# Stage borders of a two-layer attention and expert kernel taken apart by batch, and two attentions run as one

## The chip, the cores and the metric

The kernel runs on one core of a Trainium2 chip. The metric is the device time of one execution in microseconds. Three runs of the kernel before took 2279.83, 2281.70 and 2283.56 us; the median is 2281.70.

## What is computed

The input is 8 batches of 512 rows of 128 values. Layer 0 and layer 1 each go "half a feed-forward stage, attention, half a feed-forward stage" (the first call of layer 1's feed-forward block brings an attention of its own). Layer norm stands before each stage. Cut to its order:

```
x = x + 0.5 * moe0(layernorm(x))                 # 8 experts, top 2, capacity 256
x = x + attn0(layernorm(x))                      # keys and values from a convolution of stride 2, not causal
x = x + 0.5 * moe0(layernorm(x))
x = x + 0.5 * ffn1(layernorm(x))                 # ffn1: hidden = h + attn1f(ln(h)), then 16 experts on ln(hidden)
x = x + attn1(layernorm(x))                      # causal
x = x + 0.5 * ffn1(layernorm(x))
```

Every attention has 16 heads of 8 values. A mixture of experts (MoE) takes the two best experts of each row by router scores, counts the rows of each expert over all batches in order, drops those over capacity, and adds the experts' results with the routing weights. So the routing of a MoE needs the scores of all batches, while layer norm, projections and attention of a batch need that batch alone. Inside ffn1 the attention normalises twice: its input is the layer norm of a layer norm.

## The kernel before

Eight stages run one after the other, each a block that all engines enter and leave together (a barrier): moe0, attn0, moe0, attn1f, moe1, attn1, attn1f, moe1. `x` and `hid` hold all rows in on-chip memory. Ahead of them is a block that loads the inputs, zeroes `y_rows` in device memory and makes masks; behind them one that stores `x`.

**Attention** works in 32 units, four groups of heads (g = 0 to 3) for each of 8 batches. A unit makes scores on PE in chunks (12 in a causal unit, 8 otherwise), takes their exponential on ACT (L381) and multiplies by the values (L290). The maxima that the exponential subtracts are made two units ahead: PE writes a tile of scores (L236, mask at L221), DVE reduces it (L480), and three banks (`RING`) let PE be at most three tiles ahead. The maxima go through a transpose (L245), a copy on ACT (L413), a split into three bf16 parts on POOL (L577 to L583) and three DMAs on SP (L658) into rows of `qa`; the first score of the next unit (L333) waits for them. `order(u)` lists what stands between the chunks of unit u: `when` gives the chunk behind which each event comes, and all engines follow the same list. For the batch after next, POOL normalises the rows in g = 0 (L591, L593), adds the output bias in g = 1 (L601), and splits q and k in g = 3 (L551 to L558). In g = 0 of the following batch SP first issues the six writes of the k parts (L640), then the DMAs of the maxima.

**Entry of an attention:** `statistics` takes bn_stats of all 32 tiles (L99), one chain for mean and variance (L108 to L115), a square root on ACT (L134), a reciprocal; then DVE normalises batch 0 and 1 (L140).

**MoE:** `statistics` over all rows, then batch by batch rows (L140, with L853 and L855 where there are weights), four transposes (L728), a copy (L821), router scores (L736) and their copy (L823), and the store of the rows (`store_rows`). Routing on DVE follows (L881 to L958), then the experts. At the end SP waits for all results in `y_rows` and issues 16 loads into `pt` (L1056, two for each batch), and DVE adds them to `x` with 64 instructions (L1002).

## Time and profile before

One execution was profiled: 2291.9 us with a span of 2290.0 us, clock 0.846 of full speed on average. It is 10.2 us above the median of the runs shown.

| part | from (us) | to (us) |
|---|---|---|
| first block; moe0 | 0; 29.6 | 23.2; 166.3 |
| first routing instruction of moe0 (L881) | 62.57 | |
| attn0 | 166.8 | 504.0 |
| moe0 | 504.3 | 641.8 |
| attn1f | 642.3 | 1000.3 |
| moe1 | 1000.7 | 1288.3 |
| attn1 | 1288.8 | 1641.7 |
| attn1f | 1642 | 1997.2 |
| moe1 | 1997.5 | 2280.4 |
| store of x | 2280.9 | 2290.0 |

| engine | busy us | share |
|---|---|---|
| PE (matmul) | 1675.2 | 73% |
| DVE | 1365.1 | 60% |
| ACT | 995.4 | 43% |
| POOL | 892.5 | 39% |

The shares are means over stages that differ: a border is worth what its own waits say.

### The profile page before, as it was taken

How to read it: one execution, taken by the hardware profiler on the slowest of the kernel's cores; microseconds unless marked ns; L12 is line 12 of the kernel's file. 1: busy time of each engine (PE TensorE's matmuls, PEld its weight loads, DVE VectorE, ACT ScalarE, POOL GpSimd, SP SyncE). 2: the span in 40 equal slices, each digit the busy share in tenths (PEclk: the TensorE clock that was granted, in tenths of full speed). 3: DMA queues.
4: the chain of work that ended last, by engine and by line, in shares of the span. 5: the costliest groups of instructions: out<-in, count | busy, mean ns of one | idle time of the engine just before them, and what ended most of it. 6: DMA issues, size and time to landing. Idle time of an engine off the chain costs nothing. (4 is left out here: it accounts for less than half of the span.)

```text
span 2290.0 us, 45359 instructions
## 1 busy us (share of the span) xinstructions
PE 1675.2 (73%) x16814; PEld 962.0 (42%) x16816; DVE 1365.1 (60%) x3061; ACT 995.4 (43%) x2086; POOL 892.5 (39%) x1404
## 2 busy tenths in 40 slices
PE   3435778764639999972887299999689999845872
PEld 2322333324415555551343055556345655433431
DVE  6555767656267777768221577777567777584213
ACT  1212656541215767730222046666537676611220
POOL 1233444310416464200776144452045554104772
PEclk9965989875858999975899579999869999957996
DMA  6142222202423232210333323232032323012434
GB/s 213 35 131 73 58 77 61 71 2 59 140 64 105 80 89 83 59 34 24 91 87 73 103 85 101 71 100 73 2 112 75 97 74 98 3 55 46 94 83 134
DMA packets 223571, 178.29 MB, mean 78 GB/s; under 512 B 32967, under 2 KB 211279, under 8 KB 222976
## 3 DMA queue, kind: packets, MB, share of 16 engines
q1 hardware_dynamic: 213120, 157.50, 24.2%
q0 software_dynamic: 10240, 17.96, 3.9%
q8 instruction: 135, 2.21, 0.4%
q14 instruction: 76, 0.62, 0.1%
HBM read 104.47 MB, written 72.35 MB: 77 GB/s over the span
## 5 line engine op out<-in xcount | busy, mean ns | idle before, releaser
L480 DVE TENSOR_REDUCE mx<-PS 128x2 f32<-128x512 f32 (+3 forms) x1408 | 784.6, 612 | 315.2 <-PE PS L221 216.8
L381 ACT ACTIVATE pt<-PS 128x512 f32<-128x512 f32 (+2 forms) x1408 | 667.2, 533 | 350.8 <-PE PS L221 253.8
L333 PE MATMUL PS<-qa,ka 51*128 51x512 bf16 (+3 forms) x1792 | 488.0, 321 | 65.0 <-DMA qa<-nm 64.7
L236 PE MATMUL PS<-ka,qa 48*128 48x256 bf16 (+3 forms) x2048 | 509.4, 312 | 20.9 <-DMA ka<-k_parts 18.5
L221 PE MATMUL PS<-mask_q,identh 64*128 64x128 bf16 (+1 forms) x3072 | 359.3, 209 | 0.0
L290 PE MATMUL PS<-pt,vs 128*32 128x512 f32 (+3 forms) x3584 | 346.4, 479 | 0.7 <-ACT pt L381 0.7
L221 PE MATMUL PS<-mask_k,identh 64*128 64x64 bf16 (+1 forms) x3072 | 343.0, 203 | 0.0
L1015 POOL DMA_INDIRECT pt<-xn_rows,idx x160 | 165.4, 1034 | 418.5 <-DVE idx L945 269.8
L221 PEld LDWEIGHTS PS<-mask_k,identh 64*128 64x128 bf16 x3072 | 269.9, 96 | 53.1 <-issue 2.7
L221 PEld LDWEIGHTS PS<-mask_q,identh 64*128 64x128 bf16 x3072 | 278.4, 98 | 30.3 <-issue 11.5
L333 PEld LDWEIGHTS PS<-qa,ka 51*128 51x128 bf16 x1792 | 166.8, 94 | 295.3 <-issue 119.6
L577 POOL CAST nm<-nm 16x128 bf16<-16x128 f32 x128 | 36.2, 283 | 638.6 <-ACT nm L413 637.1
L839 ACT ACTIVATE pt<-PS,f1b 128x512 f32<-128x512 f32 x128 | 88.0, 687 | 318.5 <-PE PS L785 318.5
L236 PEld LDWEIGHTS PS<-ka,qa 48*128 48x128 bf16 x2048 | 174.6, 96 | 44.2 <-DMA ka<-k_parts 25.1
L795 PE MATMUL PS<-pt 128*128 128x512 f32 (+1 forms) x384 | 159.5, 562 | 0.0
L785 PE MATMUL PS<-pt 128*128 128x512 f32 (+1 forms) x384 | 153.6, 545 | 2.9 <-DVE pt L971 2.9
L254 PE MATMUL PS<-ident,xa 128*128 128x128 f32 x128 | 23.9, 317 | 149.5 <-DVE xa L140 138.1
L290 PEld LDWEIGHTS PS<-pt,vs 128*32 128x32 f32 x3584 | 81.2, 109 | 88.4 <-issue 32.6
L785 PEld LDWEIGHTS PS<-pt 128*128 128x128 f32 x384 | 76.8, 201 | 71.3 <-issue 62.7
L977 DVE COPY qa<-PS 128x512 f32<-128x512 f32 (+1 forms) x48 | 28.9, 603 | 120.1 <-PE PS L795 120.1
L795 PEld LDWEIGHTS PS<-pt 128*128 128x128 f32 x384 | 75.4, 207 | 56.7 <-issue 53.8
L1002 DVE SCALAR_TENSOR_TENSOR x<-pt,rv,x 128x128 f32<-128x128 f32 x256 | 72.9, 348 | 43.8 <-DMA pt<-y_rows 41.7
(201 smaller groups left out, 2307.2 us busy)
## 6 DMA issues: line engine op xcount, KB each, us to landing
pt<-in_f_w SPq DMA_DIRECT2D x96, 256.0 KB, 3.3
q_parts<-parts SPq DMA_DIRECT2D x192, 128.0 KB, 2.4
qa<-q_parts SPq DMA_DIRECT2D x256, 96.0 KB, 2.3
k_parts<-parts SPq DMA_DIRECT2D x144, 128.0 KB, 2.4
ka<-k_parts SPq DMA_DIRECT2D x192, 96.0 KB, 2.4
pt<-y_rows SPq DMA_DIRECT2D x64, 256.0 KB, 5.2
xn_rows<-xn SPq DMA_DIRECT2D x32, 256.0 KB, 2.3
qa<-nm SPq DMA_DIRECT2D x384, 4.0 KB
```

The costliest lines, as they stand in the source:

```text
L221: mm = pe.matmul(PS[:, bank, col + lo:col + hi], k.identh[half * HALF:(half + 1) * HALF, j, :], table[half * HALF:(half + 1) * HALF, j, lo ...
L236: mm = pe.matmul(PS[:, bank, i * n:(i + 1) * n], k.qa[rows, b % 2, g, h // 2, qb * P:(qb + 1) * P], k.ka[rows, b % 2, g, h // 2, 0:n], sta ...
L290: mm = pe.matmul(PS[32 * h:32 * h + 32, O_BANK, q0:S], k.vs[:, g, kb, h, :], k.pt[:, u % 2, at[c] + i * n:at[c] + (i + 1) * n], start=(kb ...
L333: mm = pe.matmul(PS[:, bank, i * n:(i + 1) * n], k.ka[rows, b % 2, g, h // 2, kb * P:(kb + 1) * P], k.qa[rows, b % 2, g, h // 2, q0:S], st ...
L381: nc.scalar.activation(k.pt[:, u % 2, at[c]:at[c] + len(heads) * n], PS[:, SC_BANK + c % RING, 0:len(heads) * n], ACT.Exp, scale=SCORE_SCA ...
L480: nc.vector.tensor_reduce(out, PS[:, MX_BANK + t % RING, 0:len(heads) * n] .rearrange("p (h n) -> p h n", n=n), AX.X, ALU.max).then_inc(s. ...
L577: pool.tensor_copy(hi, full).then_inc(s.nm_hi.h, 1)
L785: pe.matmul(PS[:, H_BANK + f, 0:capacity], k.w1[:, par, f * P:(f + 1) * P], k.xeT[:, par, 0:capacity], start=True, stop=True).then_inc(s.h ...
L795: mm = pe.matmul(PS[:, YT_BANK, 0:capacity], k.w2[:, par, f, :], k.hT[:, par, f, 0:capacity], start=(f == 0), stop=(f == FC - 1))
L839: nc.scalar.activation(k.hT[:, e % 2, f, 0:capacity], PS[:, H_BANK + f, 0:capacity], GELU, bias=w.b1[:, e * FC + f:e * FC + f + 1]).then_i ...
L1002: ins = nc.vector.scalar_tensor_tensor(dst[:, t * P:(t + 1) * P], k.rows_back[:, c, t, :], k.rv[:, 4 + c, t:t + 1], dst[:, t * P:(t + 1) * P],
L1015: pool.indirect_dma_start(k.xe[e % RING_E][:, t, :], None, k.xn_dram[:, :], bass.IndirectOffsetOnAxis(k.idx[:, 0, n:n + 1], 0), bounds_che ...
```

## The change

In the program the change does this:

- **Entry of attention.** The results of the experts are added batch by batch in the attention that follows (`combine`, events `cmb0`, `cmb1`); the loads now go into `xn` and `hid`. Statistics are taken for one batch at a time (`moments`), and the inverse root is a chain of eight small DVE instructions (`inverse_root`), with no ACT. Batches 0 to 3 are entered ahead of the first unit, batch b + 3 during batch b: `cmb` in g = 0, `moments` and `root` in g = 1, `root2` (the second normalisation) in g = 3.
- **Exit of attention.** Statistics of the rows for the next MoE follow one batch behind (`f_moments`, `f_root`, g = 2), POOL makes the rows (`next_rows`), PE and ACT transpose and score them two batches behind (`f_T`, `f_l`), SP stores them. Only the last batches are left for the end. The MoE starts at its routing.
- **Two attentions in one block.** attn1 and the attn1f behind it are one run of 64 units. Only attentions whose next stage is a MoE have the exit work, here in the last eight batches (`FIRST`).
- **First and last block.** The loads of x are one for each batch; weights are loaded from ACT's queue; DVE makes statistics and rows of each batch as it lands, ahead of its memsets. At the end results are added and stored batch by batch.

What a MoE computes between routing and its 16 loads is unchanged.

```diff
-def statistics(nc, k, dve, src, twice):
...
+def inverse_root(nc, chain, y, a, t):
+    bits = y.bitcast(I32)
+    chain.link(nc.vector.tensor_scalar(bits, a.bitcast(I32), 1, None, ALU.logical_shift_right))
+    chain.link(nc.vector.tensor_scalar(bits, bits, -1.0, float(ROOT_SEED), ALU.mult, ALU.add))
+    for factor, offset in ROOT_STEPS:
+        chain.link(nc.vector.tensor_tensor(t, y, y, ALU.mult))
+        chain.link(nc.vector.scalar_tensor_tensor(t, t, -factor, a, ALU.mult, ALU.mult))
+        last = nc.vector.scalar_tensor_tensor(y, t, factor * offset, y, ALU.add, ALU.mult)
...
+def moments(nc, k, chain, src, i):
...
+        ins = nc.vector.bn_stats(st[:, t, :], src[:, n * P:(n + 1) * P])
...
+        ins = nc.vector.bn_aggr(k.mv[:, i * TB + t, :], st[:, t, :])
...
+def second_deviation(nc, k, chain, i):
+    r, t, second = k.rstd[:, columns(i)], k.tmp[:, :], k.rstd2[:, columns(i)]
+    chain.link(nc.vector.tensor_tensor(t, r, r, ALU.mult))
+    chain.link(nc.vector.tensor_tensor(t, t, k.mv[:, columns(i), 1], ALU.mult))
+    chain.link(nc.vector.tensor_scalar(k.dev[:, :], t, EPS, None, ALU.add))
+    chain.link(inverse_root(nc, chain, second, k.dev[:, :], t))
+    return nc.vector.tensor_tensor(second, second, r, ALU.mult)
...
+def front_rows(eng, k, w, src, i):
+    s = k.sig
+    rows = k.xn[:, i * S:(i + 1) * S]
+    ins = normalise(eng, k, src, i, k.rstd, lambda t: rows[:, t * P:(t + 1) * P])
+    if w.ln_w is not None:
+        ins.then_inc(s.ga_step.h, 1)
+        ins = scale_rows(eng, k, w, s.ga_step, rows, i)
+    ins.then_inc(s.gx_ready.h, 1)
...
+def combine(nc, k, dve, dst, i, c):
+    if c == 0:
+        dve.wait_ge(*s.gathered[i].at(16 * 2))
...
+        ins = nc.vector.scalar_tensor_tensor(dst[:, t * P:(t + 1) * P], k.rows_back(c, t), k.rv[:, 4 + c, t:t + 1],
+                                             dst[:, t * P:(t + 1) * P], ALU.mult, ALU.add)
...
-def attention(nc, k, w, src, dst, causal, twice=False):
+def attention(nc, k, segments, front, E):
+    NB = B * len(segments)
+    U = 4 * NB
+    FIRST = NB - B
+    EARLY = 4
...
-                "q": 11, "v": 11, "out": 11, "value1": 11}
+                "q": 11, "v": 11, "out": 11, "value1": 11, "cmb0": 3, "cmb1": 9, "moments": 3, "root": 9, "root2": 5,
+                "f_moments": 4, "f_root": 9, "f_T": 8, "f_l": 11}
...
-                "q": 7, "v": 7, "out": 7}
+                "q": 7, "v": 7, "out": 7, "cmb0": 2, "cmb1": 6, "moments": 2, "root": 6, "root2": 4,
+                "f_moments": 3, "f_root": 6, "f_T": 5, "f_l": 7}
...
+        late_entry = b >= 1 and EARLY <= b + 3 < NB
+        if late_entry and g == 0 and b + 3 < B:
+            events += [("cmb0", b + 3), ("cmb1", b + 3)]
+        if late_entry and g == 1:
+            events += [("moments", b + 3), ("root", b + 3)]
+        if late_entry and g == 3 and seg(b + 3).twice:
+            events += [("root2", b + 3)]
+        if g == 2 and b - 1 >= FIRST:
+            events += [("f_moments", b - 1), ("f_root", b - 1)]
+        if g == 1 and b - 2 >= FIRST:
+            events += [("f_T", b - 2)]
+        if g == 3 and b - 2 >= FIRST:
+            events += [("f_l", b - 2)]
...
-            statistics(nc, k, dve, src, twice)
+            enter(0)
             norm(0)
+            enter(1)
...
+            for b in range(2, EARLY):
+                enter(b)
...
+            for name in ("f_moments", "f_root"):
+                front_statistics(name, NB - 1)
...
+            front_rows(nc.vector, k, front, segments[-1].dst, B - 1)
...
+            def next_rows(b):
+                pool.wait_ge(*s.fs_ready.at(b - FIRST + 1))
+                front_rows(pool, k, front, segments[-1].dst, b - FIRST)
...
+                if g == 2 and b - 1 >= FIRST:
+                    next_rows(b - 1)
...
+                if g == 2 and b - 2 >= FIRST:
+                    store_rows(sp, k, b - 2 - FIRST)
...
-        for stage in STAGES:
...
+        experts0()
+        attention(nc, k, [entry0], ffn0, 8)
+        experts0()
+        attention(nc, k, [entry1f], ffn1, 16)
+        experts1()
+        attention(nc, k, [entry1, entry1f], ffn1, 16)
+        experts1()
...
+                for i in range(B):
+                    for c in range(2):
+                        combine(nc, k, dve, x, i, c)
...
+                for i in range(B):
+                    sp.wait_ge(*k.sig.combined.at(2 * i + 2))
+                    sp.dma_start(out[i].rearrange("(t p) c -> p t c", p=P),
+                                 x[:, i * S:(i + 1) * S].rearrange("p (t c) -> p t c", c=C)).then_inc(s_out, 16)
```

DVE at the start of attn0. Before, from the end of the loop over bn_stats (L99) to the rows of batch 0:

```order
L103 COMPARE_AND_BRANCH
L108 TENSOR_TENSOR mean<-st 128x32
L109 TENSOR_TENSOR dev<-st 128x32
L110 TENSOR_TENSOR rstd<-st 128x32
L112 TENSOR_SCALAR mean<-mean 128x32
L113 TENSOR_TENSOR dev<-dev 128x32
L115 SCALAR_TENSOR_TENSOR dev<-dev,rstd 128x32
L117 RECIPROCAL rstd<-std 128x32
L140 TENSOR_SCALAR xa<-x,mean,rstd 128x128 x4
```

After, the first instructions in the block:

```order
L232 SCALAR_TENSOR_TENSOR x<-xn,rv,x 128x128 x4
L232 SCALAR_TENSOR_TENSOR x<-hid,rv,x 128x128 x4
L131 BN_STATS st<-x 128x6 x4
L134 BN_AGGR mv<-st 128x2 x4
L136 TENSOR_SCALAR dev<-mv 128x4
L115 TENSOR_SCALAR rstd<-dev 128x4
L116 TENSOR_SCALAR rstd<-rstd 128x4
L118 TENSOR_TENSOR tmp<-rstd 128x4
L119 SCALAR_TENSOR_TENSOR tmp<-tmp,dev 128x4
L120 SCALAR_TENSOR_TENSOR rstd<-tmp,rstd 128x4
```

The sums and statistics of one batch (`128x4`) have taken the place of one chain over all tiles (`128x32`), which came behind all 64 additions.

DVE in the attn1f of its own block, group g = 3 of batch 1 (`mx` are the maximum tiles, `ctx` the output of a unit). Before:

```order
L480 TENSOR_REDUCE mx<-PS 128x1 x6
L488 RECIPROCAL rec<-PS 128x16
L492 TENSOR_TENSOR ctx<-PS,rec 128x4x32
L480 TENSOR_REDUCE mx<-PS 128x1 x2
L480 TENSOR_REDUCE mx<-PS 128x2 x4
```

After:

```order
L669 TENSOR_TENSOR ctx<-PS,rec 128x4x32
L147 TENSOR_TENSOR tmp<-rstd 128x4
L148 TENSOR_TENSOR tmp<-tmp,mv 128x4
L149 TENSOR_SCALAR dev<-tmp 128x4
L115 TENSOR_SCALAR rstd<-dev 128x4
L116 TENSOR_SCALAR rstd<-rstd 128x4
L118 TENSOR_TENSOR tmp<-rstd 128x4
L119 SCALAR_TENSOR_TENSOR tmp<-tmp,dev 128x4
L120 SCALAR_TENSOR_TENSOR rstd<-tmp,rstd 128x4
L118 TENSOR_TENSOR tmp<-rstd 128x4
L119 SCALAR_TENSOR_TENSOR tmp<-tmp,dev 128x4
L120 SCALAR_TENSOR_TENSOR rstd<-tmp,rstd 128x4
```

Twelve small instructions (the twelfth is L151) stand between the sixth and the seventh maximum tile of the unit.

POOL in the same attention, from g = 2 of a batch into g = 3 (`nm` are the maxima, `vs` the values). Before:

```order
L583 TENSOR_TENSOR nm<-nm 16x128
L566 COPY vs<-vst 128x16x8
L577 CAST nm<-nm 16x128
L579 TENSOR_TENSOR nm<-nm 16x128
L581 CAST nm<-nm 16x128
```

After:

```order
L773 TENSOR_TENSOR nm<-nm 16x128
L756 COPY vs<-vst 128x16x8
L158 TENSOR_SCALAR xn<-hid,mv,rstd 128x128 x4
L167 TENSOR_TENSOR xn<-xn,l2w 128x512
L169 TENSOR_TENSOR xn<-xn,l2b 128x512
L767 CAST nm<-nm 16x128
L769 TENSOR_TENSOR nm<-nm 16x128
L771 CAST nm<-nm 16x128
```

Six instructions stand ahead of the split of the maxima of g = 3.

## Rows read from the trace of the kernel before

**Rows 1.** Stretch: us, PE, PEld, DVE, ACT, POOL busy (instructions), clock, DMA share, GB/s

```profile
690.00:980.00 290.00, 281.23 (x4192) 170.10 (x4191) 216.73 (x437) 198.69 (x445) 138.81 (x253) 0.98 0.29 82
```

**Rows 2.** Timeline: start, duration, engine, line, operation, idle before; DVE at two attention exits

```profile
503.30 0.69 DVE L499 TENSOR_TENSOR x<-PS,x 128x512 f32<-128x512 f32 x1 [4.18 <-PE PS L316]
...
536.96 0.42 DVE L881 TENSOR_REDUCE rv<-r 128x32 f32<-128x256 f32 x1 [14.43 <-ACT r L823]
...
999.66 0.69 DVE L499 TENSOR_TENSOR hid<-PS,hid 128x512 f32<-128x512 f32 x1 [3.73 <-PE PS L316]
...
1036.52 0.69 DVE L881 TENSOR_REDUCE rv<-r 128x32 f32<-128x512 f32 x1 [6.96 <-ACT r L823]
```

**Rows 3.** Timeline of DVE and ACT: the pieces of statistics, rows and scores

```profile
1000.67 7.16 DVE L99 BATCH_NORM_STATS2 st<-hid 128x6 f32<-128x128 f32 x32 [0.32 <-PEq L208]
...
38.88 1.37 DVE L140 TENSOR_SCALAR xn<-x,mean,rstd 128x128 f32<-128x128 f32 x5 [0.32 <-DMA y_rows<-xn]
...
43.77 0.20 ACT L823 ACTIVATE r<-PS 128x32 f32<-128x32 f32 x1 [1.97 <-PE PS L736]
...
71.96 0.18 DVE L918 TENSOR_SCALAR rv<-rv 128x32 f32<-128x32 f32 x1
...
159.78 6.48 DVE L1002 SCALAR_TENSOR_TENSOR x<-pt,rv,x 128x128 f32<-128x128 f32 x22
```

**Rows 4.** Timeline of SP and DVE at two attention entries

```profile
143.50 12.50 SPq L1056 DMA_DIRECT2D pt<-y_rows  x16
...
198.63 1.89 DVE L480 TENSOR_REDUCE mx<-PS 128x2 f32<-128x512 f32 x3 [8.79 <-PE PS L236]
...
1264.26 13.44 SPq L1056 DMA_DIRECT2D pt<-y_rows  x16
...
1320.59 6.39 DVE L480 TENSOR_REDUCE mx<-PS 128x1 f32<-128x512 f32 x12 [10.34 <-PE PS L221]
```

**Rows 5.** Timeline of PEld: first score of a batch's second group, causal attentions

```profile
781.06 0.09 PEld L333 LDWEIGHTS PS<-qa,ka 51*128 51x128 bf16 x1 [1.58 <-DMA qa<-nm]
...
819.98 0.09 PEld L333 LDWEIGHTS PS<-qa,ka 51*128 51x128 bf16 x1 [1.92 <-DMA qa<-nm]
...
1578.53 0.09 PEld L333 LDWEIGHTS PS<-qa,ka 51*128 51x128 bf16 x1 [1.41 <-DMA qa<-nm]
...
1740.60 0.09 PEld L333 LDWEIGHTS PS<-qa,ka 51*128 51x128 bf16 x1 [2.17 <-DMA qa<-nm]
```

**Rows 6.** Timeline of POOL and SP in one batch of a causal attention

```profile
802.67 0.28 POOL L577 CAST nm<-nm 16x128 bf16<-16x128 f32 x1 [7.83 <-ACT nm L413]
...
804.48 0.61 POOL L551 CAST parts<-q 128x512 bf16<-128x512 f32 x1
...
812.29 4.83 SPq L640 DMA_DIRECT2D k_parts<-parts  x6
```

**Rows 7.** Groups of POOL instructions by form: count, busy us, mean ns, idle before

```profile
L593 POOL TENSOR_SCALAR xa<-x,mean,rstd 128x128 f32<-128x128 f32 x96 | 75.3, 786 | 0.0
...
L601 POOL TENSOR_TENSOR hid<-hid,afob 128x512 f32<-128x512 f32 x16 | 20.2, 1267 | 0.0
```

**Rows 8.** Timeline of DVE in the same batch, late maximum tiles of two units

```profile
797.38 1.36 DVE L480 TENSOR_REDUCE mx<-PS 128x2 f32<-128x512 f32 x3 [0.94 <-PE PS L221]
...
807.49 1.36 DVE L480 TENSOR_REDUCE mx<-PS 128x2 f32<-128x512 f32 x3 [1.35 <-PE PS L221]
```

**Rows 9.** Timeline of DVE and POOL at the entry of the third attention

```profile
1306.52 1.21 DVE L507 CAST parts<-k 128x512 bf16<-128x512 f32 x1 [5.29 <-ACT k L408]
...
1308.49 0.43 DVE L511 CAST parts<-restk 128x512 bf16<-128x512 f32 x1
...
1306.30 1.15 POOL L558 TENSOR_TENSOR parts<-rest,parts 128x512 bf16<-128x512 f32 x1
```

**Rows 10.** Timeline of PEld in the first attention, and the stretch behind it

```profile
294.43 0.10 PEld L333 LDWEIGHTS PS<-qa,ka 51*128 51x128 bf16 x1 [4.12 <-DMA qa<-nm]
...
295.00:304.00 9.00, 9.00 (x46) 3.08 (x42) 5.41 (x10) 4.94 (x10) 2.80 (x6) 0.50 0.26 76
```

454 lines of the change are left out of this document (258 added, 196 removed).

## The prediction

> **What bounds the kernel now.** I read the stretches stage by stage, then the timelines at the borders, then who waits in the middle of an attention. In a causal attention PE sets the pace: 281 of 290 us busy at a clock of 0.98, with DVE at 217, ACT at 199 and POOL at 139 [rows 1]. At the borders PE is idle or at half clock and DVE runs a chain: from the last residual of an attention (ends 503.99 and 1000.35) to the first routing instruction of the MoE pass 33.0 and 36.2 us [rows 2]. At an entry SP alone takes 12.5 us to issue its 16 loads, so the block of the experts is not left before 156.0, and the first maximum tile is reduced at 198.6; at the third entry it is 1277.7 and 1320.6 [rows 4]. A batch of a causal attention takes 38.9 us (781.06 to 819.98); over the border of attn1 and attn1f three batches take 162.1 us [rows 5]. I write g0 to g3 for the four units of a batch. The profile shows one small wait a batch: the first score of g1 stands 1.92 us for the DMA of the maxima [rows 5], at the end of a chain: split of the maxima in g3 (802.67), split of q and k (804.48 to 812.3), six k writes on SP for 4.83 us, three DMAs, score at 819.98 [rows 6].
>
> **Prices.** A batch costs DVE: bn_stats 4 x 7.16/32 = 0.9 us, a small instruction 0.18 and 0.04 to the next, so 0.22 [rows 3]. bn_aggr is not in the trace; between free and a small instruction's 0.22 I take 0.15 each, as it is nearest to the small one. Moments are then 0.9 + 0.6 + 0.2 = 1.7, a root (8 links) 1.8, the second root (12) 2.6. Results added: 8 x 6.48/22 = 2.4; four rows 4 x 1.37/5 = 1.1 [rows 3]. Entering a batch is 2.4 + 1.7 + 1.8 = 5.9, or 8.5 with the second root.
>
> **What the borders give back**, against the profiled execution (2291.9):
> - *Exits.* Behind the last residual stay moments 1.7, root 1.8, rows 1.1, then transposes, copy, scores: from the end of the first rows (38.88 + 1.1 = 40.0) to the first copied scores (43.97) 4.0 us [rows 3], and 0.5 to change blocks: 9.1, with two row-wide multiplications 1.4 more in the causal ones. 33.0 - 9.1 = 23.9; 36.2 - 10.5 = 25.7 twice. Together **75**.
> - *Join.* 162.1 - 3 x 38.9 = **45** [rows 5].
> - *Entries.* DVE cannot start when the first results land, since SP's issue holds the old block. attn0: 156.0 + 0.6, one entry 5.9, rows 1.1, second entry 5.9, convolutions, rows, split of the first keys and their waits 11 (what the same timeline has between them now), entries 2 and 3 11.8: first tile at 192.4 instead of 198.6, so 6. attn1: 1277.7 + 0.6 + 5.9 + 1.1 + 5.9 + 1.1, keys and values 4.4, then 11.8: 1308.5 instead of 1320.6, so 12. attn1f in between pays the second root four times, 5. Beside POOL's first splits some small instructions wait (below), 2 each: **17** in all.
> - *First block.* DVE: 5 us until x is there, 8 x 4.6, then the memsets it did before (18 us): 60 instead of 62.6. The 36 weight loads on ACT, SP's rate being about 0.5 us each, are issued by 22 us and cost nothing, as PE and ACT need 2.7 us a batch and DVE 4.6. If that cover fails, it costs their remaining part, some 5 us. **2**.
> - *End.* 16 issues again hold the block; then 8 x 2.4 and a store of one batch, where before the adding began with the first load: **-3**.
>
> Sum 75 + 45 + 17 + 2 - 3 = 136.
>
> **What the loops must pay.** The same work now stands in loops whose PE is full.
> - *POOL's rows.* In g2 they wait for `f_root`, which is behind the tenth maximum tile (797.38 + 0.7 [rows 8]), so until 799.9; then 4 x 0.786 + 2 x 1.267 = 5.7 us [rows 7], until 805.6. The maxima of g3 were split at 802.67: 2.9 us late, and with them splits, k writes and the score that already waits 1.92. **2.9** a batch, in the five batches that still split. In attn0 there are no weights (3.1 us); there the 3.5 us more of DVE in g2 decide, 2.0.
> - *Second root.* It stands behind the sixth tile of g3 (804.6), exactly when POOL begins its eight instructions of splits. Rows show that the two hinder one another: a cast of 128x512 takes 1.21 us where a POOL instruction ran until 1307.45, and 0.43 a moment later without one [rows 9]. So each of the twelve links may wait for the POOL instruction in flight. Bounds: none waits, 2.6 us; each waits, eight instructions of 7.8 us and four free links, 8.7. I take two links for one POOL instruction, since 0.2 us lies between two of POOL's and a link needs as much: six of eight, 5.9. PE can be three tiles ahead; the tenth tile (reduced from 807.49 [rows 8]) then comes B - 1.7 late: **4.2**. 1.9 of it only replaces the old wait: 2.3 net; where POOL's rows are late too, their 2.9 covers it.
> - The Trainium skill, page "SBUF — State Buffer", section "Who interferes with whom", says that a DVE instruction with two SBUF inputs contends with a GpSimd one that reads SBUF and that the loser blocks for the whole instruction. By the letter of that the second root would be at the 8.7 end; the row on the cast agrees with the rule, and no row shows it for 4 columns.
> - *Adding results in g0*, beside POOL's rows: 8 instructions, 2.4 alone, some 5 with waits; 1.5 a batch in batches 1 to 4, 1.0 where others cover it.
> - *Local bursts* (moments and root in g1, in g2): each some 0.2 to 0.5 above the slack of three tiles, **0.7** a unit.
> - *PE*: four transposes and four scores, 1.1 us a batch.
> - *SP's store and ACT's two copies*: nothing; SP has nothing due behind it in g2, ACT is at 69%. If SP were late in g2, the maxima's DMAs would be, 0.5 us.
>
> attn0: 5 x 2.0 + 4 x 1.5 = 16. attn1f alone: 4 x (2.9 + 1.0 + 1.4 + 1.1) + 4.0 + 2 x 1.8 = 33. Joined: first four batches 2.2 each, next four (second root, no exit) 3.0, next four 2.9 + 1.4 + 1.1 = 5.4, last three 7.6: 50.
> - *Clock.* In attn0 PE waits 4.12 us for the maxima and then works from 295 to 304 at 0.50, the 1.2 GHz level [rows 10]. A loop that is full loses half such a stretch, 4.5 at most; I take 3.5. Twelve second roots leave gaps of 4.2, on the edge; half of them: 6 x 3.5 = **21**.
>
> Costs 16 + 33 + 50 + 21 = 120. Net 136 - 120 = 16 to 17 us gained: 2275 for a profiled execution, and by the same step from the median 2281.7 - 16.7 = **2265**. So an edit that empties borders of some 136 us should return little of it.
>
> **Rivals.**
> 1. *Small links wait for nobody.* Speaks for it: they touch four columns. Against: rows 9. Entries 6 more; attn0 11, attn1f 29, joined 36, clock 10 (gaps of 3.4 from POOL's rows): 142 - 86 = 56 gained, **2226**.
> 2. *Slower: the second root as a hold.* Place: g3 of batches 1 to 4 of attn1f and 5 to 12 of the joined run, where each link waits for one POOL instruction. Root 8.7, PE idle 7.0 each time, and the clock falls each time. attn0 16, attn1f 44, joined 71, clock 12 x 3.5 = 42: 173 against 134: **2321**. By the rule of the Trainium skill named above this is what happens. It decides from gaps of about 4.2 us with a fallen clock in all twelve: then it is already 21 more than forecast and the gain is gone.
> 3. *The change does not do what it says:* if leaving the experts' block did not wait for SP's issue, the additions would start at the first landing and three entries and the end gain some 9 each: **2230**. Against it: the 12.5 us of issue, which nothing shortens.
>
> **How the numbers follow.** My forecast 0.42, rival 1 0.25, rival 2 0.26, rival 3 0.02, the rest (a misjudged border, a deeper queueing on POOL) 0.05. A measurement tells 0.2%, 4.6 us, from no change. The forecast has some 20 us to either side, so of its 0.42 some 0.05 is within the bound and 0.03 slower; rivals 1 and 3 are faster, rival 2 slower but for 0.02. Faster 0.63, same 0.08, slower 0.29. The forecast alone: 2243 to 2288. The range leaves out a tenth on either side: 2212 to 2320.
>
> **What would show it.** Right: from the last residual to the first routing instruction 9 to 11 us; first maximum tile of attn0 some 36 us behind SP's last issue; the inverse root's links in g3 well over 0.22 us each, in g1 near it; the score of g1 waiting about 5 us less PE's own stalls in exit batches; half-clock stretches inside the causal loops. Wrong: links of 0.22 us beside POOL (rival 1), PE gaps of 7 us in g3 (rival 2), `combine` beginning before SP's last load is issued (rival 3), or a batch of the joined run without exit work over 45 us or under 39.

## The result, and the profile after

The changed kernel takes 2380.8 us (median of 9 runs, 2375.2 to 2392.9) against 2282.5 of the kernel before on the same chip: ratio 1.044, 95% interval 1.0419 to 1.046. It is **slower by 98 us**, where 17 us less were forecast. The profiled execution has a span of 2384.0 us, 94.0 over the one before.

From the page of the kernel after: busy time of the engines, and two of its costliest groups.

```profile
PE 1756.3 (74%) x16814; PEld 983.3 (41%) x16816; DVE 1521.9 (64%) x3888; ACT 989.6 (42%) x2064; POOL 1011.4 (42%) x1536
...
L657 DVE TENSOR_REDUCE mx<-PS 128x2 f32<-128x512 f32 (+3 forms) x1408 | 792.5, 612 | 302.2 <-PE PS L345 226.2
...
L360 PE MATMUL PS<-ka,qa 48*128 48x256 bf16 (+3 forms) x2048 | 541.2, 324 | 135.3 <-DVE mx L657 125.9
```

PE is busy 81 us more than before, though little was given to it: for the most part it ran slower. And its maximum matmuls (L360) waited 126 us for DVE to have reduced an earlier tile (L657).

The borders did what was forecast. The kernel after at two of its three exits, timeline of DVE (last residual, first routing instruction):

```profile
514.43 0.69 DVE L676 TENSOR_TENSOR x<-PS,x 128x512 f32<-128x512 f32 x1 [4.18 <-PE PS L440]
...
523.72 0.42 DVE L1025 TENSOR_REDUCE rv<-r 128x32 f32<-128x256 f32 x1 [4.34 <-PEq L332]
...
1060.65 0.69 DVE L676 TENSOR_TENSOR hid<-PS,hid 128x512 f32<-128x512 f32 x1 [4.19 <-PE PS L440]
...
1071.43 0.69 DVE L1025 TENSOR_REDUCE rv<-r 128x32 f32<-128x512 f32 x1 [4.38 <-PEq L332]
```

From the end of the residual to routing it is 8.6 and 10.1 us, where it was 33.0 and 36.2 [rows 2]; at the third exit it is 10.1 again.

The loss is in the loops. I measure each by its *score stretch*, from the first to the last score matmul. Here are these stretches before (attn0, attn1f, attn1, attn1f) and after (attn0, attn1f, joined run); the columns are those of rows 1.

```profile
209.00:493.00 284.00, 222.13 (x1554) 88.65 (x1554) 182.29 (x335) 172.43 (x342) 110.73 (x232) 0.88 0.23 63
692.00:992.00 300.00, 290.88 (x4311) 174.79 (x4311) 215.92 (x437) 208.79 (x468) 139.39 (x256) 0.99 0.28 78
1334.00:1634.00 300.00, 291.35 (x4303) 174.68 (x4301) 216.35 (x438) 207.75 (x468) 120.75 (x232) 0.99 0.28 78
1690.00:1990.00 300.00, 290.79 (x4317) 175.03 (x4316) 216.08 (x437) 208.82 (x468) 139.40 (x256) 0.99 0.28 78
```

```profile
196.00:503.00 307.00, 242.47 (x1618) 97.13 (x1618) 221.86 (x555) 176.69 (x353) 132.60 (x260) 0.84 0.23 64
674.00:1049.00 375.00, 335.81 (x4380) 198.37 (x4380) 280.71 (x706) 216.97 (x479) 179.85 (x298) 0.90 0.24 67
1355.00:2104.00 749.00, 674.56 (x8858) 397.75 (x8858) 563.31 (x1354) 434.48 (x959) 328.83 (x570) 0.90 0.24 69
```

Read each row in three parts: length less PE busy is PE's idle time; PE busy times (1 - clock) is about what the clock cost (the clock of a row is its mean over busy and idle time, so this part is good to some 5 us); the rest is work at full clock.

| stretch | longer by | idle | clock | work |
|---|---|---|---|---|
| attn0 | 23 | 2.7 | 12.1 | 8.2 |
| attn1f | 75 | 30.1 | 30.7 | 14.2 |
| joined, against attn1 and attn1f | 149 | 56.6 | 61.6 | 30.8 |

So 104 of 247 us are a slower TensorE clock and 89 are idle time. 55 us between the two stretches of before fell away with the join; they are not in the table. But what PE did in them moved into the joined run. Before:

```profile
1635.00:1690.00 55.00, 29.50 (x162) 15.42 (x155) 30.40 (x91) 9.71 (x16) 12.93 (x20) 0.57 0.18 51
```

29.5 us busy at 0.57 are 17 us at full clock, so 17 of the 30.8 us of work come with the join and are no cost of entries or exits. Neither clock nor idle time is a shortage of DVE: at 281 of 375 us it is far from full. The timeline shows what happens, in g3 of a batch of attn1f: DVE, then PE, then stretches of 2 us.

```profile
807.65 0.29 DVE L669 TENSOR_TENSOR ctx<-PS,rec 128x128 f32<-128x128 f32 x1
807.86 0.98 DVE L147 TENSOR_TENSOR tmp<-rstd 128x4 f32<-128x4 f32 x1
808.87 0.19 DVE L148 TENSOR_TENSOR tmp<-tmp,mv 128x4 f32<-128x4 f32 x1
...
810.02 1.22 DVE L119 SCALAR_TENSOR_TENSOR tmp<-tmp,dev 128x4 f32<-128x4 f32 x1
...
813.19 0.16 DVE L151 TENSOR_TENSOR rstd<-rstd 128x4 f32<-128x4 f32 x1
```

```profile
813.88 0.39 PE L360 MATMUL PS<-ka,qa 48*128 48x256 bf16 x1 [3.25 <-DVE mx L657]
```

```profile
808.00:810.00 2.00, 2.00 (x12) 0.45 (x10) 1.81 (x6) 1.29 (x3) 1.78 (x4) 1.00 0.04 8
810.00:812.00 2.00, 0.63 (x10) 0.39 (x6) 1.91 (x3) 0.60 (x1) 1.91 (x4) 1.00 0.01 2
812.00:814.00 2.00, 0.12 (x1) 0.12 (x2) 1.90 (x6) 0.00 (x0) 1.86 (x3) 0.58 0.02 4
814.00:816.00 2.00, 2.00 (x30) 1.84 (x28) 1.96 (x4) 0.38 (x1) 1.86 (x3) 0.50 0.12 27
...
820.00:822.00 2.00, 2.00 (x24) 0.95 (x23) 1.77 (x3) 1.77 (x3) 0.00 (x0) 0.50 0.75 206
```

The second root occupies DVE for 5.5 us. PE has three banks of maximum tiles, fills them and stands 3.25 us. Then it works, but at 0.50 (1.2 GHz) until past 822. The same happens behind a burst that I had hardly priced. DVE, later in that batch, with POOL's bias beside it, and PE behind it:

```profile
835.37 0.86 DVE L131 BATCH_NORM_STATS2 st<-x 128x6 f32<-128x128 f32 x4
836.27 0.38 DVE L134 BATCH_NORM_AGGREGATE mv<-st 128x2 f32<-128x6 f32 x4
836.68 1.37 DVE L136 TENSOR_SCALAR dev<-mv 128x4 f32<-128x4 f32 x1
```

```profile
836.77 1.25 POOL L792 TENSOR_TENSOR hid<-hid,afob 128x512 f32<-128x512 f32 x1
```

```profile
838.70 0.33 PE L360 MATMUL PS<-ka,qa 48*128 48x384 bf16 x1 [2.20 <-DVE mx L657]
```

One addition on 128x4 takes 1.37 us where it took 0.17 at 155.01 with POOL idle: POOL is inside a 1.25 us instruction, and both end together. The moments take 2.7 us (1.5 with POOL idle) and PE idles 2.20.

### The profile page after: what moved, and what is told of

It reads as the page before. It is cut to its first block and busy times, and to the rows that moved or that the text cites. A ratio compares the mean times of both kernels' runs of the same rounds, so it can differ in the third digit from the quotient of the medians.

```text
span 2384.0 us, 45708 instructions
## 1 busy us (share of the span) xinstructions
PE 1756.3 (74%) x16814; PEld 983.3 (41%) x16816; DVE 1521.9 (64%) x3888; ACT 989.6 (42%) x2064; POOL 1011.4 (42%) x1536
## 5 line engine op out<-in xcount | busy, mean ns | idle before, releaser
L657 DVE TENSOR_REDUCE mx<-PS 128x2 f32<-128x512 f32 (+3 forms) x1408 | 792.5, 612 | 302.2 <-PE PS L345 226.2
L519 ACT ACTIVATE pt<-PS 128x512 f32<-128x512 f32 (+2 forms) x1408 | 676.6, 533 | 483.2 <-PE PS L345 394.8
L360 PE MATMUL PS<-ka,qa 48*128 48x256 bf16 (+3 forms) x2048 | 541.2, 324 | 135.3 <-DVE mx L657 125.9
L469 PE MATMUL PS<-qa,ka 51*128 51x512 bf16 (+3 forms) x1792 | 518.9, 335 | 32.6 <-DMA qa<-nm 32.5
L414 PE MATMUL PS<-pt,vs 128*32 128x512 f32 (+3 forms) x3584 | 385.5, 527 | 0.0
L345 PE MATMUL PS<-mask_q,identh 64*128 64x128 bf16 (+1 forms) x3072 | 379.8, 217 | 0.0
L345 PE MATMUL PS<-mask_k,identh 64*128 64x64 bf16 (+1 forms) x3072 | 365.0, 210 | 0.0
L767 POOL CAST nm<-nm 16x128 bf16<-16x128 f32 x128 | 36.1, 282 | 658.6 <-ACT nm L551 591.3
L345 PEld LDWEIGHTS PS<-mask_k,identh 64*128 64x128 bf16 x3072 | 285.5, 100 | 60.3 <-issue 12.0
L345 PEld LDWEIGHTS PS<-mask_q,identh 64*128 64x128 bf16 x3072 | 292.3, 102 | 35.5 <-issue 12.8
L360 PEld LDWEIGHTS PS<-ka,qa 48*128 48x128 bf16 x2048 | 177.8, 98 | 163.1 <-DVE mx L657 144.3
L1158 POOL DMA_INDIRECT y_rows<-pt,idx x80 | 79.9, 998 | 39.0 <-issue 22.3
```

The lines of the kernel that those rows point to most:

```text
L345: mm = pe.matmul(PS[:, bank, col + lo:col + hi], k.identh[half * HALF:(half + 1) * HALF, j, :], table[half * HALF:(half + 1) * HALF, j, lo ...
L360: mm = pe.matmul(PS[:, bank, i * n:(i + 1) * n], k.qa[rows, b % 2, g, h // 2, qb * P:(qb + 1) * P], k.ka[rows, b % 2, g, h // 2, 0:n], sta ...
L414: mm = pe.matmul(PS[32 * h:32 * h + 32, O_BANK, q0:S], k.vs[:, g, kb, h, :], k.pt[:, u % 2, at[c] + i * n:at[c] + (i + 1) * n], start=(kb ...
L469: mm = pe.matmul(PS[:, bank, i * n:(i + 1) * n], k.ka[rows, b % 2, g, h // 2, kb * P:(kb + 1) * P], k.qa[rows, b % 2, g, h // 2, q0:S], st ...
L519: nc.scalar.activation(k.pt[:, u % 2, at[c]:at[c] + len(heads) * n], PS[:, SC_BANK + c % RING, 0:len(heads) * n], ACT.Exp, scale=SCORE_SCA ...
L657: nc.vector.tensor_reduce(out, PS[:, MX_BANK + t % RING, 0:len(heads) * n] .rearrange("p (h n) -> p h n", n=n), AX.X, ALU.max).then_inc(s. ...
```

## The experiments

Theory A: a *burst* of DVE work (a stretch in which it reduces no maximum tile) costs what PE idles behind it, and again what the clock loses when it falls. Rival B: the work itself is too much for DVE, or for PE, wherever it stands. A drift to keep in mind: attn0's score stretch came out between 277 and 288 us in the seven kernels that leave its loop as it was, so less than about 6 us is not read there.

**1. Spread the side work.** All entry and exit work of DVE in the loops goes into a queue, and DVE takes one piece of it per chunk (two in attn0):

```diff
+                    if name == "score":
+                        step(share)
...
-                        entry(name, n)
+                        queue.append(drip(nc, k, chain, s, name, seg, n, FIRST))
...
-                if g == 2 and b - 1 >= FIRST:
+                if g == 3 and b - 1 >= FIRST:
                     next_rows(b - 1)
```

The last hunk moves POOL's next rows one head group later, to just ahead of the splits of q and k.

> The same side work on VectorE (combines, moments, roots, second roots, next stage's statistics), but one instruction or link of it per chunk (two in attn0) instead of bursts; the next rows on POOL one head group later. Theory A (the price is the burst: the three banks of max tiles run out, TensorE idles and its clock falls to half afterwards): the idle time and the half clock go, what is left is the work itself; attn1f loop from 398 to 325 to 345 us, joined loop from 766 to 660 to 700, attn0 loop from 325 to 300 to 310; in all 2200 to 2260. Theory B (VectorE's total load, 12 us more a batch, is the bound, however it is placed): the loops stay within 10 us of the changed kernel's, 2360 to 2400.

2309.3 us, ratio to before 1.0116 (1.0083 to 1.0149): 71 us less than the changed kernel, with the same work.

```profile
196.00:519.00 323.00, 247.48 (x1619) 99.05 (x1619) 227.44 (x555) 176.10 (x353) 132.49 (x260) 0.82 0.22 61
689.00:1045.00 356.00, 331.70 (x4384) 198.19 (x4382) 266.45 (x704) 216.83 (x480) 179.69 (x298) 0.93 0.25 71
1349.00:2028.00 679.00, 637.38 (x8863) 382.79 (x8861) 527.53 (x1354) 432.76 (x959) 329.01 (x570) 0.97 0.27 76
```

The joined scores fall by 70 us to 679, as theory A has it: idle 42 where it was 74, clock 0.97. (The expectation counts loops with more around them, 398, 766 and 325 us in the changed kernel; what compares is by how much they change.) But attn1f fell by 19 where A has 53 to 73, attn0 grew by 15, and the time lies between the two theories (2200 to 2260, 2360 to 2400). B fails for the joined run; A does not explain all.

Part of the rest is the other half of the edit, the rows ahead of the splits. The splits end later, the writes of the k parts with them, and the DMAs of the maxima stand behind these. In five batches of the joined run PE now waits 4.2 to 5.9 us for them:

```profile
1822.47 0.60 PE L571 MATMUL PS<-qa,ka 51*128 51x512 bf16 x1 [4.91 <-DMA qa<-nm]
```

PE's waits for the maxima's DMAs add up to 32.8, 15.8 and 27.7 us in the three stretches, against 22.5, 3.9 and 6.0 in the changed kernel.

**2. Take parts out.** Exits behind the loop (events `f_...` removed, all eight batches after the last residual); `EARLY = B`, so that a first half enters ahead of its loop; no second root in the loop (this kernel leaves it out: one multiply by 1 writes the first root in its place); and of the exits only TensorE's and ScalarE's part behind the loop.

```diff
-            events += [("f_moments", b - 1), ("f_root", b - 1)]
...
-            events += [("f_T", b - 2)]
...
-    EARLY = 4
+    EARLY = B
...
-                if name == "root2":
+                if name == "root2" and b >= EARLY:
+                    nc.vector.tensor_scalar(k.rstd2[:, columns(i)], k.rstd[:, columns(i)], 1.0, None,
+                                            ALU.mult).then_inc(s.st_ready.h, 1)
+                elif name == "root2":
                     second_deviation(nc, k, chain, i).then_inc(s.st_ready.h, 1)
```

> Exits undone: statistics, rows, transposes and scores of the next stage behind the last residual, batch by batch, instead of in the loop. If the exit's share of the loop cost is what it is by its busy time (about 21 of 73 us of added VectorE work in attn1f's loop), that loop falls from 398 to about 370 and the joined one from 766 to about 735, against some 30 us more behind each of three loops: 2395 to 2420. If each exit burst costs as much as an entry burst (idle and half clock), attn1f's loop falls to about 350 and the joined one to 720, and the time is 2355 to 2385.

> All eight entries of a stage taken ahead of its loop; only the second half of the joined run still enters in its loop. Theory A (an in-loop entry costs its burst twice over): attn0's run-up grows by about 28 and attn1f's and the joined run's by about 36 us each (four entries of 7 to 9 us), the loops shrink by 4 x 5 us in attn0, 4 x 12 in attn1f and 4 x 4.5 in the joined run; 2385 to 2405. If the last two of these are larger than read, under 2380.

> The second root of the in-loop entries is left out: one multiply writes the first root in its place (12 batches). By the prediction's price (burst 5.9 less 1.7 of slack, and half of the clock drops) 12 x 6 = 70 us go: 2305 to 2315. If the idle of 3.3 us and the 10 us at half clock behind it are both the burst's, 12 x 8 = 96 us: 2280 to 2290. If VectorE's stall is made up elsewhere in the batch, under 30 us: above 2350.

> Of the exits only TensorE's and ScalarE's part (transposes and scores of the next stage) moves behind the loop; statistics, rows and stores stay in it. If that part is the exits' price (16 transposes and logits stretches of some 2.1 us a batch, at either clock), the scores' stretches fall by 15 to 20 us each: attn0 from 307 to 288 to 292, attn1f from 375 to 355 to 360, joined from 749 to 730. If the price is the two VectorE bursts and GpSimd's rows, they stay within 5 us: 302 to 307, 370, 745. Behind each loop 12 to 16 us more either way: about 2365 to 2375, or 2415.

Score stretches, by their first and last score matmul:

| kernel | time, ratio to before | attn0 | attn1f | joined |
|---|---|---|---|---|
| changed | 2380.8, 1.044 | 307.0 | 374.9 | 748.9 |
| exits behind the loop | 2394.7, 1.048 | 283.3 | 348.9 | 715.5 |
| first halves enter ahead | 2385.7, 1.045 | 305.8 | 336.3 | 721.3 |
| no second root in the loop | 2325.1, 1.018 | 306.5 | 356.9 | 705.0 |
| TensorE's exit part behind | 2409.3, 1.056 | 303.4 | 361.7 | 733.8 |
| before | | 284.5 | 300.7 | 300.6 + 300.4 |

- Exits cost the loops 23.7, 26.0 and 33.4 us, 83 in all; the borders got back 24.4, 26.1 and 26.1 against the kernel before. So alone they bring nothing, and may lose some 6 us. The run without them is slower all the same, since it does the exits batch by batch behind the loop: 37.4, 49.2 and 49.2 us from residual to routing, more than the 33.0 and 36.2 of the kernel before. TensorE's part is 3.6 (not clear of the drift), 13.2 and 15.1 of the 83; six batches of a loop have it, so 2.2 and 2.5 us each in the causal ones. Behind the loop it cost 23 to 24 us a border, where 12 to 16 were expected.
- Four entries in the loop cost nothing in attn0, 38.6 in attn1f (9.7 each) and 27.6 in the joined run's first half, where there is no second root (6.9 each). Ahead of the loops they cost the same again: from routing to first score 21, 31 and 20 us more, so the time stays.
- The second root costs 18.0 / 4 = 4.5 us in attn1f and 43.9 / 8 = 5.5 in the joined run. In all 56 us by the time of the kernel, under the 70 of the prediction's price and far from 96.
- What is left of the joined run, 748.9 - 601.0 - 33.4 - 27.6 = 87, is PE's 17 us from between the two stretches and, if the parts add up, 70 us for its second half's eight entries: 8.8 each, 5.5 of it the second root and **3.3 the moments and the first root**. By the first halves, less second root and combines (about 1 us a batch, see 6), these cost 4.3 in attn1f and 5.6 in the joined run.

**3. The price of a burst by itself.** Into the kernel before goes a chain of dependent multiplies on a tile of its own, once a batch but the last in the causal loops (7 bursts each): 8, 16 and 30 links in attn1f, attn1 and the last attn1f; once beside POOL's splits (g3, as the second root), once where POOL is idle (g1).

```diff
+        if g == 3 and causal and b < B - 1:
+            events += [("burst", b)]
...
+                    elif name == "burst":
+                        for _ in range(LINKS):
+                            nc.vector.tensor_tensor(k.dm[:, :], k.dm[:, :], k.dm[:, :], ALU.mult).then_inc(s.dm_step.h, 1)
+                            steps[0] += 1
+                            dve.wait_ge(*s.dm_step.at(steps[0]))
```

> The kernel before with a chain of dependent 128x4 multiplies on VectorE once a batch (7 a loop), in the fourth head group behind the sixth maximum tile, where the changed kernel has its second root: 8 links (1.6 us) in attn1f, 16 (3.2 us) in attn1, 30 (6.0 us) in the last attn1f, whose score stretches are 300.7, 300.6 and 300.4 us without it. Nothing is left out. Theory A (idle of the burst less about a microsecond and a half, and half clock behind any idle of a microsecond or more): 0 to 2, 3 to 5 and 7 to 9 us a burst, so 301 to 315, 322 to 336 and 350 to 363; 2360 to 2380 in all. The prediction's price (burst less 1.7, half clock only behind the long ones half of the time): 0, 1.5 and 6 us: 301, 311, 343; about 2335. If the batch makes the stall up: under 2300.

> The same chains of 8, 16 and 30 links, in the second head group behind the ninth maximum tile, where GpSimd is idle, instead of beside its splits. A link then takes 0.2 us: 1.6, 3.2 and 5.9 us. If a burst's length is its price, less about one microsecond (3.9 us cost 2.5 to 3, 7.8 cost 7, 10.5 cost 9.6 beside the splits), the score stretches come out at 301 to 306, 315 to 320 and 333 to 338 us, 2345 in all. If the place beside the splits was the price (splits late, next keys late), they come out under 304, 308 and 320.

2417.5 us (1.0584) beside the splits, 2335.1 (1.022) in quiet. Neither came out as expected (2360 to 2380 and 2345): beside the splits the bursts came out at twice the planned length, and in quiet the 16 links cost less than forecast and the 30 more. The bursts of 16 links, in either place, and the quiet one of 30, from the timelines of DVE; beside the splits the first six of a loop are long, and the seventh, where POOL splits nothing any more, is as short as in quiet:

```profile
1431.19 7.79 DVE L545 TENSOR_TENSOR dm<-dm 128x4 f32<-128x4 f32 x16
...
1659.41 3.10 DVE L545 TENSOR_TENSOR dm<-dm 128x4 f32<-128x4 f32 x16
```

```profile
1470.72 3.10 DVE L545 TENSOR_TENSOR dm<-dm 128x4 f32<-128x4 f32 x16
...
1805.67 5.84 DVE L545 TENSOR_TENSOR dm<-dm 128x4 f32<-128x4 f32 x30
```

Stretches with the quiet bursts of 16 and 30 links:

```profile
1332.00:1642.00 310.00, 296.12 (x4315) 177.73 (x4314) 231.67 (x549) 209.49 (x468) 120.43 (x232) 0.99 0.27 76
1697.00:2038.00 341.00, 308.78 (x4305) 181.89 (x4303) 248.97 (x648) 212.34 (x468) 139.05 (x256) 0.93 0.24 69
```

| burst | length, us | stretch longer | price of one |
|---|---|---|---|
| 8 links, quiet | 1.52 | 0.4 | 0.1 |
| 16, quiet | 3.10 | 9.9 | 1.4 |
| 8, beside splits (six) | 3.94 | 17.8 | 3.0 |
| 30, quiet | 5.84 | 41.1 | 5.9 |
| 16, beside splits (six) | 7.79 | 48.5 | 7.9 |
| 30, beside splits (six) | 10.5 | 67.5 | 10.3 |

The last column is for one of seven bursts in quiet, and for one of the six long ones beside the splits, with the seventh taken off at its quiet price. The place sets the length (0.19 us a link in quiet, 0.49 beside the splits for 8 and 16 links), and the price goes with the length in either place: from 5.8 us on it is the whole length. The 5.84 us burst shows its halves: idle (341 - 308.8 - 9.2) / 7 = 3.3 us, clock (308.8 x 0.07 - 2.9) / 7 = 2.7. At 3.10 us PE's idle is 0.7 a burst more than without and the clock stays at 0.99: its single waits there are 1.6 us and less. Behind the 3.94 us bursts PE waits 1.82 us, and the clock falls each of the six times:

```profile
733.71 0.28 PE L241 MATMUL PS<-ka,qa 48*128 48x256 bf16 x1 [1.82 <-DVE mx L485]
```

**4. Is it the idle time that costs the clock?** TensorE repeats score tiles while it would idle behind those bursts, first too few, then enough.

```diff
+    FILL = ({8: 2}, {6: 3, 7: 3, 8: 4}, {6: 5, 7: 5, 8: 5})[k.loops] if causal else {}
...
-                for i, h in enumerate(heads):
+                for i, h in enumerate(heads * (1 + again)):
```

> The same bursts, and TensorE repeats score tiles while it would idle behind them: two tiles once more behind the 16 links (1.2 us of work), three tiles twice more behind the 30 (3.6 us); none behind the 8. Nothing is left out. If half of the price is the clock that falls with the idle (theory A), the filled loops come out shorter though TensorE does more: attn1 8 to 15 us and the last attn1f 15 to 25 us less than without filling. If the idle alone is the price, or the clock doesn't answer to it, they stay the same or grow by up to 8 and 25 us.

> The bursts of 8, 16 and 30 links as in the two runs before (they took 3.9, 7.8 and 10.5 us beside GpSimd's splits), with as many repeated score tiles as fill TensorE's whole idle time behind them: 2, 10 and 15 more of some 0.5 us. If the clock falls because TensorE idles, no drop to half is left behind the bursts and the score stretches come out 10 to 19 us under those with bursts alone: attn1f 318 to 308, attn1 349 to 332, last attn1f 368 to 350. If the clock falls for another reason, or the idle time is the whole price, they stay within 3 us or grow.

2415.0 us and 2375.9 us against 2417.5. Too little filling changed nothing (318.3, 348.4 and 367.2 against 318.5, 349.1 and 367.9): the bursts were twice as long as planned, PE's longest waits behind them only went from 5.7 to 5.1 and from 8.4 to 6.8 us, and the clock still fell. Of the full filling, attn1:

```profile
1332.00:1654.00 322.00, 313.67 (x4610) 193.15 (x4608) 250.39 (x550) 209.04 (x468) 120.50 (x232) 0.99 0.26 73
```

TensorE does some 24 us more work, idles 8.3 us as without bursts, keeps 0.99, and the stretch is 322.2 instead of 349.1. Part of this is that its six long bursts took 5.90 us here, not 7.79. By the table six such bursts and a short one cost 6 x 5.9 + 1.4 = 37 us; here the stretch is 21.6 longer, with PE's idle time exchanged for work. So 15 us are the clock's, 2.5 a burst. The two other loops did not reach what was expected: in attn1f PE's waits shrank to 1.1 us, the clock rose only from 0.95 to 0.97, and 314.0 came out, not 308; in the last attn1f waits of 4.2 us were left, the clock fell behind each, and only 4 us came back.

**5. The changed kernel with its second root in quiet**, right behind the first.

```diff
-        if late_entry and g == 3 and seg(b + 3).twice:
+        if late_entry and g == 1 and seg(b + 3).twice:
             events += [("root2", b + 3)]
```

> The changed kernel with the second root moved from the fourth head group, beside GpSimd's splits (5.9 us), to the second, right behind the first root (some 2.5 us there, 4.2 us with the first). By length less one microsecond, 0.6 and 4.9 us become 3.2 for each of twelve entries: 25 to 30 us less, 2350 to 2358. If one long burst is worse than two apart, no gain: 2375 to 2385.

2351.3 us (1.0289), 30 less: the time as expected, though almost all of it in the joined run (748.9 to 723.5; attn1f 374.9 to 371.8).

**6. Which part is which.** POOL's rows moved behind the splits; combines in the experts' block (for all eight batches, none in the loop); entries spread alone; exits spread alone.

```diff
-                if g == 2 and b - 1 >= FIRST:
-                    next_rows(b - 1)
...
                         split(0, b + 2)
                         split(1, b + 2)
+                if g == 3 and b - 1 >= FIRST:
+                    next_rows(b - 1)
...
-            events += [("cmb0", b + 3), ("cmb1", b + 3)]
...
                     elif name in ("cmb0", "cmb1", "moments", "root", "root2"):
-                        entry(name, n)
+                        queue.append(drip(nc, k, chain, s, name, seg, n, FIRST))
...
                     elif name in ("f_moments", "f_root"):
-                        front_statistics(name, n)
+                        queue.append(drip(nc, k, chain, s, name, seg, n, FIRST))
...
-                if g == 2 and b - 1 >= FIRST:
+                if g == 3 and b - 1 >= FIRST:
                     next_rows(b - 1)
```

The first hunk is the late rows, behind the splits. The last two belong to the exits spread alone: their rows stand ahead of the splits, as in the first experiment.

> The changed kernel with GpSimd's next rows behind the splits of q and k in the fourth head group, not ahead of the fourth group's maxima in the third. If the rows hold those splits up by the predicted 2.9 us a batch (five batches in each causal stretch), attn1f's scores fall from 375 to about 360 and the joined ones from 749 to 734: 2350. If VectorE's bursts alone set the pace, both stay within 5 us and attn0's at 307: 2375 to 2385.

> The changed kernel with all combines back in the experts' block (VectorE waits 18 us there anyway): none behind the barrier, none in a loop. Four combines of 2.3 us leave each run-up, so routing to first score is 9 us shorter three times. In the loops, at the predicted 1.5 us a batch four batches give 6 us each in attn0, attn1f and the joined run: 2335 to 2340. As a burst like the others (2 x 1.7 us, half of the 6.9 us that a first-half entry costs) they give 14 in either causal run and nothing in attn0: about 2325.

> The changed kernel with the entries' work one piece per chunk and the exits as bursts. The eight spread entries of the joined run's second half cost 28 us in the join alone, where bursts cost some 87 here, so the joined scores fall by 60 to 75 us, attn1f's by 15 to 25; attn0, where entries in the loop cost nothing, stays at 303 to 309. 2285 to 2305. If the spread entries were what made attn0 15 us longer, attn0 goes to 320.

> The changed kernel with the exits' statistics one piece per chunk (two in attn0) and the rows one head group later; entries as bursts. VectorE's part of the exits costs some 11 to 18 us in a causal stretch as bursts; spread, half of it goes: attn1f 375 to 366, joined 749 to 740, 2360 to 2370 in all. If the exits spread are what made attn0 longer, attn0 goes from 307 to about 322.

| kernel | time, ratio | attn0 | attn1f | joined |
|---|---|---|---|---|
| rows late | 2383.2, 1.046 | 305.1 | 373.6 | 742.8 |
| combines in the block | 2374.6, 1.038 | 312.4 | 371.6 | 743.8 |
| entries spread | 2298.1, 1.008 | 314.3 | 352.4 | 674.4 |
| exits spread | 2378.2, 1.042 | 321.8 | 366.6 | 733.9 |

Where the changed kernel has them, in g2, the rows hold nothing up worth 2.9 us a batch: 1.3 and 6.1 us came back, not 15. Combines cost 3.3 and 5.1 for four, about 1 us a batch; ahead of the loop they gave nothing, since the experts' block then adds all eight batches: a miss. Spread entries, at 2298.1 within their forecast, account for all of the first experiment's gain and more. The exits spread came out at 2378.2, above their 2360 to 2370. One batch of the joined run with a second-half entry, in bursts (changed kernel) and spread:

```profile
1647.00:1696.00 49.00, 43.01 (x571) 24.62 (x572) 38.09 (x87) 27.40 (x60) 21.06 (x37) 0.91 0.23 67
```

```profile
1643.00:1684.00 41.00, 39.87 (x568) 23.67 (x560) 35.12 (x88) 27.19 (x60) 20.98 (x37) 1.00 0.29 82
```

49 us against 41 for the same work of DVE (87 and 88 instructions); before it was 38.9 [rows 5]. Spreading the exits, with their rows ahead of the splits, is what lengthens attn0 (321.8); spread entries alone leave it at 314.3, hardly beyond the drift. There PE waits 36.1 us for the DMAs of the maxima, against 22.5 in the changed kernel, and that is nearly all of the 15 us; 11.0 and 25.9 us in the two other loops, against 3.9 and 6.0. No run spreads the exits and leaves the rows where they were.

**7. A better kernel.** Only the join is kept. First halves enter ahead of the loop and exits stand behind it, for all rows at once; the second half's entries are spread. First as it is, then with one chain for four batches and the combines ahead of the barrier:

```diff
+        if g == 2 and NB > B and b in (4, 8):
+            events += [("group", (b - 4) // 4)]
...
             result(E - 1)
+            for i in range(B):
+                for c in range(2):
+                    combine(nc, k, dve, dst, i, c)
```

> Of the change only the join is kept. Entries of attn0, of attn1f and of the joined run's first half stand ahead of the loop for all rows at once, exits behind it for all rows at once, as in the kernel before; the joined run's second half enters in the loop, one link per chunk. Theory A (bursts): eight spread entries add work of some 5 us to VectorE's 28.5 a batch and stay under TensorE's 37.6, so they cost 1 to 3 us each against the 55 us of drain and fill between the two loops: joined scores 610 to 625 us, 2235 to 2260 in all. Theory B (an in-loop entry costs about 10 us a batch however placed, as the changed kernel's second half does by the runs so far): joined scores near 680, 2290 to 2310.

> The join alone again, with two things mended that the runs named: the second half's entries for four batches at once (one chain of links on 128x16 in place of four on 128x4), still one piece per chunk, and the combines back in the experts' block, ahead of the barrier that VectorE waited 18 us for. Theory A (what the join alone still paid was 160 extra waits for a link and the barrier): joined scores from 629 to 605 to 615 us, routing to first score 6 us shorter in each of three stages, 2240 to 2260 in all. Theory B (the joined run's 28 us are the work itself): joined scores 622 to 630, 2258 to 2270.

2280.2 us, ratio 0.9998 (0.9985 to 1.0011), the same as the kernel before, and **2240.2 us, 0.982 (0.9802 to 0.9838)**, 1.8% below it. Their joined stretches:

```profile
1348.00:1977.00 629.00, 611.05 (x8798) 366.45 (x8796) 494.11 (x1134) 425.68 (x948) 288.47 (x528) 0.99 0.28 79
```

```profile
1318.00:1933.00 615.00, 598.12 (x8808) 360.86 (x8809) 461.14 (x1009) 423.92 (x949) 288.41 (x528) 1.00 0.29 81
```

The first was expected at 2235 to 2260: its joined scores (629) came out just above the 610 to 625 planned, and from routing to first score it took 5.6 to 8.5 us more than before in each of three stages. With the combines behind the barrier DVE waits 18 us there, and in the kernel before it adds during that time. The second mends this. In it the join is worth 300.6 + 55.2 + 300.4 - 614.4 = 42 us: of the 55 us between the stretches, 13 come back as PE's moved work and the entries.

## Why the prediction was wrong

It missed by 116 us and beyond its range, in the direction of rival 2 and past its 2321. The profiled executions close: the loops are 244.6 us longer by their score stretches; 55.2 fell away between two of them, 67.5 from last score to routing, 24.4 from routing to first score and 5.4 in the first block, and 1.9 came on at the end: 94.0.

- **Borders: right.** *Exits* 75: measured 24.4 + 26.1 + 26.1 = 77 from the last residual, 67.5 from the last score, as the residual comes later behind it. *Join* 45: the 55 us between the stretches, of which 17 of PE's work stay; 42 net of spread and grouped entries. *Entries* 17: from routing to first score 146.3 became 139.2, 154.5 became 150.6 and 297.3 became 283.9, so 24. *First block* 2: 5.4 (routing at 57.15 instead of 62.57). *End* -3: -1.9. DVE did wait for the block's end, 17.7 to 20.6 us, so rival 3 was out.
- **Second root: length and price right, its place in the sum not.** Taken 5.9 us long; measured 5.5 to 5.9, from 807.86 and from 1662.81, and 0.16 to 0.19 us for a free link. The rule of the Trainium skill (page "SBUF — State Buffer", "Who interferes with whom"), by whose letter it would have been 8.7, shows in the links that met one of POOL's instructions of 128x512: the one at 811.46 takes 1.00 us and ends with POOL's. Others slip through, though only 0.06 to 0.09 us lie between two of POOL's instructions and not the 0.2 that I took, and beside POOL's 16x128 instructions two links with two inputs took 0.19 and 0.16. (The cast in rows 9 has one input; that row did not bear on a rule for two.) The root's price, 4.2 and half of a clock drop of 3.5, so 5.9, was measured at 4.5 and 5.5. But the sum added 2.3 of the 4.2 in four batches only and let POOL's rows cover it in the eight others, and the rows cost little.
- **Local bursts, "0.7 a unit": this step failed.** Moments and first root of an entry cost 3.3 to 5.6 us a batch in the causal loops, against 0.7. All local bursts of the causal loops, entries and exits, stood for 20 us in the sum; if the parts add up, the runs give some 90, the clock in it: entries 17, 22 and 26, exits 59 less TensorE's 28 and the rows' 7. I had compared each burst with the slack of three tiles as if it stood alone and in quiet. The moments run into POOL's bias (2.7 us, where 1.7 was taken), and a contention that I had argued at length for twelve links I left out for one.
- **The clock: 21 forecast, 104 measured.** It lies inside the prices above, and is what the forecast lacked most. I let it fall only behind half of the second roots, from rows in which the gap was 4.12 us [rows 10]. It fell behind gaps of 3.25 and 2.20 us as well, behind entries and exits alike, and each drop cost some 2.5 to 2.7 us (3.5 taken). PE's idle time, 89 us, is near the 84 left of the 120 when the clock's 21 and PE's 15 are taken off; that is luck in part, since the rows' share of it did not come and that of the local bursts did.
- **PE's work:** 1.1 us a batch was taken in 14 batches of the causal loops, none in attn0: 15. Of the 53 measured, 17 moved with the join; the exits make 7, 8 and 7 in the three loops (more in time, as part of it runs at half clock); some 14 stay open.
- **POOL's rows, 2.9 a batch: not where they stand.** Moving them behind the splits gave 1.3 and 6.1 us. PE's waits for the maxima's DMAs, which the rows should have lengthened, are 3.9 us in all of attn1f. The chain that I had followed is real, though: with the rows directly ahead of the splits, in the first experiment, these waits are 15.8. **Combines, 1.5:** 1.

So rival 2 had the sign and its mechanism (gaps of DVE, with the clock in all of them), but put the price on a longer second root, where it was the many short bursts.

*Open:* why the exits cost attn0 24 us of which TensorE's part is 3.6 (some 14 of the 24 are the clock, 0.84 against 0.89 without them); and why the quiet second root gave attn1f only 3 us.

## What to carry to other kernels

- When work moves from a border into a loop whose pacing engine runs a few tiles ahead of another, price the longest stretch in which that other engine serves no tile, not its busy share: here 3.1 us cost 1.4 and 5.8 us cost 5.9. One piece per chunk, the whole entry of a batch cost at most 3.5 us in the join alone (28 us for eight, with PE's moved work in them), and 1.7 when four batches shared a chain.
- Count the clock with every such gap, the short ones too; in the changed kernel more was lost while TensorE was busy again (104 us) than while it was idle (89). And price a small DVE instruction by what GpSimd does beside it: a single one can last as long as GpSimd's instruction, and a chain of them took 1.8 to 2.6 times its quiet length.
- A border where an engine waits anyway (here DVE, 18 us of barrier) is a free place for work that the loop has to pay for.

## What the runs showed of the hardware

- A chain of dependent 128x4 multiplies on DVE took 0.19 us a link with POOL idle and 0.49 beside POOL's splits (8 and 16 links). A one-input addition on 128x4 was held as well (1.37 us instead of 0.17, beside an instruction of 1.25 us).
- TensorE stood at half clock behind idle gaps of 2.20 and 3.25 us in the changed kernel, and behind gaps of 1.82 us six times of six; in a loop whose gaps were 1.6 us and less it stayed at 0.99. The length of one gap does not decide alone: with the filled 8-link bursts the clock fell in a loop whose waits on DVE were 1.1 us (0.97).
- With the gaps filled by useless matmuls (10 tiles a burst) the loop became shorter than without: 322.2 us against 349.1, though part of that is shorter bursts.
